# Later and wider-spaced side work in attention, earlier expert choice in the last batch, and twelve output copies on ScalarE

### Which function is being tuned?

```
x: (4, 512, 128), 16 heads of 8, E = 8 experts, D = 128, F = 344
sa, ca, ga, sb, cb, gb = silu(c) @ wmod          # ga, gb kept away from 0
h = layernorm(x) * (1 + ca) + sa
q, k = l2norm(layernorm(h) @ w_q), l2norm(layernorm(h) @ w_k);  v = h @ w_v
m = (0.5 + 0.5*tanh(15*(q@k.T - 0.27))) * gate_q * gate_k    # per head, 512 x 512
x = x + ga * ((m @ v) @ w_o + b_o)
h = layernorm(x) * (1 + cb) + sb
logits = h @ Ws + bs;  top 2 of 8, softmax of the two
x = x + gb * sum over the two experts of weight * ((silu(h@Wg) * (h@Wu)) @ Wd)
```

### What does the change do?

Step numbers of pieces are moved: the fourth projection piece one step later in batches 1 and 2 and two later in batch 0 (the third one later there), in batches 0 to 2 the gate piece three steps later, the transposes of q and k one step later, the logit piece of batches 1 and 2 from step 11 to 9. In batch 3 the rank piece goes from step 9 to 11 and the first tiles' transposes from 12 to 13. VectorE's order before and in batch 3 changes with it: the tile counts go ahead of the h2T copy, the first tile table ahead of the second weight split, and the choice of experts ahead of the last two weight splits; the final scaling of the modulation moves into rounds 11 and 12 of the expert loop. GpSimd stores batch 2's rows before it computes the residual of batch 3. In the expert loop ScalarE makes the last batch's h2T copy and the copies of the first 12 down products, in place of VectorE.

```diff
--- before.py
+++ after.py
@@ -58,17 +58,18 @@
     YRING = 13
     STEPS = QUADS * TT
     HEAT_START = (2, 4, 14, 4, 4)
-    QKV_STEPS = ((2, 3, 4, 5), (0, 1, 3, 4), (0, 1, 3, 4))
+    QKV_STEPS = ((2, 3, 5, 7), (0, 1, 3, 5), (0, 1, 3, 5))
     H_STEP, H1_STEP = 14, 1
-    GATE_STEPS, CSUM0_STEP = (6, 5, 5, 4), 7
-    GT_STEPS, TURN_STEPS = (9, 8, 8), ((10, 11), (9, 10), (9, 10))
+    GATE_STEPS, CSUM0_STEP = (9, 8, 8, 4), 9
+    GT_STEPS, TURN_STEPS = (10, 8, 8), ((11, 12), (10, 11), (10, 11))
     PROJ_STEPS = (0, 2, 2, 1)
     H2T_STEPS = (0, 7, 7, 5)
-    LOGIT_STEPS = (0, 11, 11, 7)
-    RANK_STEPS = (0, 15, 13, 9)
-    TURN_W_STEPS = (0, 15, 13, 8)
+    LOGIT_STEPS = (0, 9, 9, 7)
+    RANK_STEPS = (0, 15, 13, 11)
+    TURN_W_STEPS = (0, 15, 13, 9)
     HEAT_STEPS = ((8, 9, 12, 13, 15), (6, 8, 12, 13), (6, 8, 10, 12, 14), (2, 3, 6, 8, 10, 11, 12, 13, 14, 15))
-    TILE_STEP = 12
+    TILE_STEP = 13
+    SCALAR_EVICTS = 12
     LAST_X1, LAST_CENTER, LAST_NORM, LAST_TURN, LAST_LOGIT, LAST_RANK = 1, 2, 3, 4, 5, 7
     MODS_FIRST = 3
     SPAIRS = 3
@@ -335,7 +336,7 @@
             order.append(key)
 
         def by_scalar(key):
-            return key[0] in ("q", "gate", "mod", "weight") or key in (("h", 0), *(("qkv", 0, tt) for tt in range(TT)))
+            return key[0] in ("q", "gate", "mod", "weight") or key in (("h", 0), ("h2T", B - 1), *(("qkv", 0, tt) for tt in range(TT)))
 
         def freed(*key):
 
@@ -707,8 +708,8 @@
             weights(13)
             weights(14)
             weights(15)
+            store_rows(2, 0, 8)
             residual(3)
-            store_rows(2, 0, 8)
             pad_ids(NK * P, 2)
             norm2(3)
             second_rows(3)
@@ -839,6 +840,13 @@
                 turned(j - 1)
                 if j == LAST_LOGIT + 1:
                     turn_w(B - 1)
+                if j == LAST_TURN:
+                    r = full("h2T", B - 1)
+                    act.wait_ge(ring_full, USE[("logit", B - 2)] + 1)
+                    a.activation(h2T[:].rearrange("p t d -> p (t d)"), r[:], ACT.Copy).then_inc(ring_free_act, 1)
+                if 2 <= j < SCALAR_EVICTS + 2:
+                    act.wait_ge(down_done, j - 1)
+                    a.activation(yv[:, j - 2], y_bank(j - 2)[:, 0:D], ACT.Copy).then_inc(y_ready, 1)
             for i in range(YRING):
                 act.wait_ge(scattered[i], 16 * len(range(i, SLOTS, YRING)))
             for b in range(B):
@@ -1269,13 +1277,13 @@
                 post_h2(b - 1)
                 weights(n + 1)
                 prep_gates(b + 1)
+                post_logit(b - 1)
                 prep_lo(b + 1, 0)
                 weights(n + 2)
                 prep_lo(b + 1, 1)
                 if b + 2 < B:
                     norms_stats(b + 2)
                     norms_center(b + 2)
-                post_logit(b - 1)
                 if b + 2 < B:
                     norms_h(b + 2)
                 largest(b - 1)
@@ -1297,18 +1305,18 @@
             post_x1(B - 2)
             post_center(B - 2)
             post_norm(B - 2)
+            tile_counts(False)
+            running_sum()
             post_h2(B - 2)
             weights(n)
-            weights(n + 1)
-            tile_counts(False)
-            running_sum()
             tile_table(0, FIRST_TILES)
             take_tiles(FIRST_TILES)
+            weights(n + 1)
             post_logit(B - 2)
+            largest(B - 2)
+            choose(B - 2)
             weights(n + 2)
-            largest(B - 2)
             weights(n + 3)
-            choose(B - 2)
             ranks(B - 2)
             addresses(B - 2)
             row_weights(B - 2)
@@ -1316,8 +1324,6 @@
             running_sum()
             tile_table(FIRST_TILES, EARLY - FIRST_TILES)
             take_tiles(EARLY - FIRST_TILES)
-            mod_sizes(1, gqe[:], gv[:])
-            mod_gates(1, gqe[:], gv[:])
 
             def last_post(j):
                 if j == LAST_X1:
@@ -1326,8 +1332,6 @@
                     post_center(B - 1)
                 if j == LAST_NORM:
                     post_norm(B - 1)
-                if j == LAST_TURN:
-                    post_h2(B - 1)
                 if j == LAST_LOGIT:
                     post_logit(B - 1)
                     largest(B - 1)
@@ -1343,6 +1347,10 @@
                     running_sum()
                 if j == LAST_RANK + 3:
                     tile_table(EARLY, LATE)
+                if j == LAST_RANK + 4:
+                    mod_sizes(1, gqe[:], gv[:])
+                if j == LAST_RANK + 5:
+                    mod_gates(1, gqe[:], gv[:])
 
             def x_low(j):
                 dve.wait_ge(turned_hi_ready, max(j + 1, 2))
@@ -1361,7 +1369,7 @@
                                            S[:, j % 2, 1, 0:F], ALU.mult, ALU.mult).then_inc(hid_ready, 1)
                 if j + 2 < SLOTS:
                     x_low(j + 2)
-                if j >= 2:
+                if j >= SCALAR_EVICTS + 2:
                     m = j - 2
                     dve.wait_ge(down_done, m + 1)
                     if m >= YRING:
```

### What does the profiler show before the change?

How to read it: one execution, slowest core, us unless ns; L and a number is a source line. 1 busy time by engine, 2 the same in 40 slices (tenths; PEclk the granted TensorE clock), 3 DMA queues, 4 the chain that set the end, 5 groups by cost and what they waited for, 6 DMA issues and landing times.

```text
span 280.5 us, 6050 instructions
## 1 busy us (share of the span) xinstructions
PE 242.0 (86%) x1663; PEld 138.0 (49%) x1663; DVE 188.2 (67%) x667; ACT 181.0 (65%) x304; POOL 139.9 (50%) x183
## 2 busy tenths in 40 slices
PE   2999889999999999999986598898999999999400
PEld 1454222333234332342332123898998999999300
DVE  7788986776888868945728860888954445454156
ACT  2464869998898978989896287444444455554100
POOL 6405655831556254877671471145777454444500
PEclk9999999999999999999999689999999999999955
DMA  5431336033443453124542221102234332101183
GB/s 121 136 100 32 102 94 169 19 99 95 131 114 90 103 137 93 48 79 131 153 136 59 61 77 41 40 13 64 89 100 108 94 89 65 43 28 40 37 326 123
DMA packets 25687, 25.79 MB, mean 92 GB/s; under 512 B 6152, under 2 KB 18504, under 8 KB 25656
## 3 DMA queue, kind: packets, MB, share of 16 engines
q1 hardware_dynamic: 21704, 19.62, 26.0%
q0 software_dynamic: 2272, 4.72, 5.1%
q10 hardware_dynamic: 1680, 1.07, 1.2%
HBM read 10.75 MB, written 6.78 MB: 62 GB/s over the span
## 4 chain that ended last, share of the span: by engine, by line
PE 60%; DVE 16%; SPq 7%; ACT 6%; issue 6%; DMA 3%; POOL 1%; ACTq 0%; POOLq 0%; DVEq 0%
PE AV L1465 12%; PE S L1597 8%; PE S L1452 6%; ACT tanh L818 4%; SPq L454 4%; SPq L455 3%; PE S L1563 3%; PE AV L1584 3%; PE R L1584 3%; PE R L1395 3%; PE R L1405 3%; PE S L1564 2%; PE S L1565 2%; PE S L1566 2%; PE S L1567 2%
## 5 line engine op out<-in xcount | busy, mean ns | idle before, releaser
L818 ACT ACTIVATE tanh<-S 128x1024 f32<-128x1024 f32 x128 | 121.5, 1044 | 17.8 <-PE S L1452 17.7
L1465 PE MATMUL AV<-tanh,gvz 128*32 128x512 f32 x512 | 71.4, 619 | 0.0
L718 POOL DMA_INDIRECT yrows<-proj,qkT x39 | 37.8, 969 | 30.4 <-DVE proj L1369 26.2
L838 ACT ACTIVATE sg<-S 128x344 f32<-128x344 f32 x39 | 17.8, 457 | 42.6 <-PE S L1568 42.6
L1452 PEld LDWEIGHTS S<-QA,KA 32*128 32x128 f32 x256 | 14.1, 183 | 57.8 <-ACT tanh L818 35.4
L1360 DVE SCALAR_TENSOR_TENSOR hid<-sg,qkT,S 128x344 f32<-128x344 f32 x39 | 22.3, 572 | 28.5 <-ACT sg L838 28.0
L637 POOL DMA_INDIRECT xrows<-h2x,addr x32 | 31.8, 995 | 12.7 <-issue 8.0
L1452 PE MATMUL S<-QA,KA 32*128 32x512 f32 x256 | 36.4, 500 | 1.4 <-ACT tanh L818 0.9
L1597 PE MATMUL S<-wd,hidT 128*128 (+1 forms) x234 | 32.7, 276 | 0.0
L1597 PEld LDWEIGHTS S<-wd,hidT 128*128 128x128 f32 (+1 forms) x234 | 29.2, 192 | 0.2 <-issue 0.2
L555 POOL TENSOR_TENSOR rstd<-ve,mhalf 128x4 f32<-128x4 f32 x8 | 8.4, 1048 | 30.8 <-DVE ve L904 30.6
(11 more groups left out here) (233 smaller groups left out, 454.8 us busy)
## 6 DMA issues: line engine op xcount, KB each, us to landing
QA<-qkT SPq DMA_DIRECT2D x60, 64.0 KB
KA<-qkT SPq DMA_DIRECT2D x60, 64.0 KB
qkT<-xrows SPq DMA_DIRECT2D x39, 66.0 KB, 1.9
wraw<-in_L_ffn_Wg SPq DMA_DIRECT2D x8, 172.0 KB, 2.7
wraw<-in_L_ffn_Wu SPq DMA_DIRECT2D x8, 172.0 KB, 2.4
xin<-in_L_attn_x SPq DMA_DIRECT2D x4, 256.0 KB, 5.5
wd<-in_L_ffn_Wd SPq DMA_DIRECT2D x8, 128.0 KB
room<-yrows SPq DMA_DIRECT2D x4, 256.0 KB, 4.6
```

The lines of the kernel that those rows point to most:

```text
L718: pool.indirect_dma_start(yrows, bass.IndirectOffsetOnAxis(ap=xg.bitcast(I32)[:, j % XRING, D:D + 1], axis=0), yv[:, j % YRING], None).the ...
L818: a.activation(tanh[:, n % 4], S[:, n % SPAIRS], ACT.Tanh, bias=-THRESHOLD * SHARPNESS, scale=SHARPNESS).then_inc(tanh_ready, 1)
L1465: last = mm(AV[32 * lane:32 * lane + 32, :], gvz[:, kt, i, lane], tanh[:, n % 4, lane % 2], start=s == 0, stop=s == STEPS - 1)
```

### How fast was the old version?

| what | value |
|---|---|
| time, median of 3 | 282.78 us |
| profiled execution: its time, its span | 282.26 us, 280.5 us |
| busy: TensorE, VectorE, ScalarE, GpSimd | 242.0, 188.2, 181.0, 139.9 us |
| L818 tanh, 128 times | first starts at 26.5 us, last at 171.7 us; 1044 ns mean of one |
| L1465 values matmul, 512 times | 619 ns mean of one |
| stretch 70 to 105 us | TensorE busy 34.25 us, ScalarE 31.73, granted clock 1.00 |
| stretch 105 to 140 us | TensorE busy 34.13 us, ScalarE 32.37, granted clock 1.00 |
| stretch 147 to 157 us | TensorE busy 4.57 us, ScalarE 6.21, granted clock 0.95 |
| stretch 157 to 165 us | TensorE busy 7.45 us, ScalarE 3.68, granted clock 0.64 |
| stretch 190 to 222 us | TensorE busy 30.71 us, VectorE 20.85, ScalarE 15.48 |
| stretch 222 to 262 us | TensorE busy 39.75 us, VectorE 19.69, ScalarE 20.80 |

### What was predicted before the run?

Attention was taken to run at ScalarE's tanh pace where TensorE feeds it, the expert loop at TensorE's. Sum: 282.8 - 5.9 (batch 3) - 1.2 (expert loop) + 1.1 (batches 1 and 2) = 276.8 us, range 273.8 to 280.5.

### Faster or slower?

Slower: a run takes 4.8% more time than it did.

The kernel after takes 295.06 us (median of 4 runs, 294.79 to 299.03) against 282.43 us for the kernel before (4 runs, 281.83 to 282.94); the ratio is 1.048, 95% interval 1.039 to 1.057. The profiled execution took 295.34 us and spans 293.6 us, where that of before spans 280.5.

A forecast was written before the change was run, and what follows sets the result against it.

The forecast's parts named there:

- The gain in batch 3: Batch 3, rank piece later and choice of experts earlier: gains 5.9 us, 4.96 of empty ScalarE and 0.9 of slow steps.
- The loss in batches 1 and 2: Gate piece behind h2T, same bank: up to 2 us waiting per batch, half hidden; 1.1 us lost in sum.
- the spread of the projections: Batches 1 and 2: projection pieces spread over later steps give back about 0.5 us each.
- the "little" that batch 0 was to cost: Batch 0, step 12: the k transposes may hold up batch 1 a little; no size given.
- The rows at hand: Profile rows cited for batches 1 and 2: VectorE comes to the h2T copy 7.2 us after the last projection copy.
- the case for "slower": Unhidden one-bank waits, 2 to 3 us in three batches, lower clock behind each, batch 1 late: about 285 us; slower 0.06.
- 1.2 us from taking copies off VectorE: First eight expert rounds: VectorE loses up to twelve copies and a 0.69 us copy; small waits go, 1.2 us.
- the 0.76 us wait at round 8: Expert loop, round 8: this wait and small ones like it should go, 1.2 us together.
- the later rounds: Expert loop after the first eight rounds: no such wait to give, so no gain was counted.
- Its third part: Batch 1, within the slower case of about 285 us: it starts late for want of its operands.

### Why was the prediction wrong?

The forecast was 276.8 us, in a range of 273.8 to 280.5, with 0.87 on faster; measured were 295.06 us.

**The main cause.** In batches 1 and 2 the change puts the gate transposes into the step right behind the transposes called h2T (the normalized rows of the batch before, turned), while the last projection comes one step later. All such pieces of TensorE work pass through one PSUM bank in turn, and VectorE copies h2T out of it only after a long chain of its own that starts at the last projection copy (7.2 us). In each of the two batches TensorE stands still for 3.37 us at the gate piece. ScalarE runs dry behind it, and the granted clock falls to the lower level for 6.8 and 13.7 us. With only these two moves put into the kernel before, in batches 1 and 2, it went from 283.17 to 293.37 us. With the gate pieces (and batch 0's value sum) put back at their old steps the changed kernel went from 295.06 to 282.57 us. All moved steps of batches 0 to 2 together cost 18.4 us: with them as before, the changed kernel took 276.67 us.

**The gain in batch 3: mechanism right, size too small.** I counted 5.9 us for a rank piece that no longer waits for the choice of experts: 4.96 us of empty ScalarE and 0.9 of slow steps. The stretch from batch 3's first tanh to the first silu became 7.8 us shorter. The count left out the step before the wait, 3.7 us long in the timeline before and 1.8 after. There ScalarE itself stood 1.6 us for VectorE, for the difference of the two best logits (kernel before):

```profile
153.42 0.20 ACT L779 ACTIVATE th<-dl 128x4 f32<-128x4 f32 x1 [1.63 <-DVE dl L1093]
```

With batch 3's change alone the kernel took 276.69 us against 283.29 on the same chip.

**The loss in batches 1 and 2: the step that failed.** The prediction saw this wait, and priced it as "up to 2 us of waiting in each of the two batches, half of it hidden by scores in stock", with 0.5 us a batch given back by the spread of the projections: 1.1 us in sum. (These terms give 1.0; the last 0.1 can only be the "little" that batch 0 was to cost.) Measured: 7.6 and 9.5 us. Of the 7.6 in batch 1, 3.3 are the two moves with the clock still up, 3.1 the lower clock, and about 1.2 the other moved pieces (transposes, logits and the rank piece, which waits 1.2 us for VectorE).
- The wait. I took the start of VectorE's copy, at about 117 us, for the time at which the bank is free, and moved it by less than the full step. A step is 2.3 us there, and the copy itself 0.7: from 115.57, where the copy started before, that gives 118.6 for its end, against a wish for the bank near 115.1. That is 3.5 us, and the trace shows 3.37. The rows at hand had the right number.
- Hiding. ScalarE had only the scores of one step in stock, two tanh, and then stood still: it worked 7.4 us of the 14 around the first wait. Nothing was hidden: with the two moves alone, in the batch where the clock stayed up, a wait of 3.38 us made the batch 3.3 us longer.
- The clock. I had the lower clock in the case for "slower" alone, though the profile of before showed it right behind a wait, at a mean of 0.64 over 8 us. With the whole change, but the waits filled with idle matmuls that add zeros, the clock stayed up in both batches; they went from 42.5 and 44.6 us to 39.4 and 39.8, so the clock cost 8.0 us. By the Trainium skill, page "TensorE: Matmul & The Clock Gate", section "HAM oscillation — how this bites in real kernels", a matmul kernel that waits between bursts is throttled again and again, and the extra time is half of the time spent at the lower clock. The trace agrees that the clock falls behind waits, though not behind every one; half of 20.5 us would be 10.2 us as an estimate from that page, and the runs gave 8.0 back. That it is less may come from ScalarE setting the pace in parts of those stretches; this was not tested.
- The way back. The spread of the projections does lighten single steps (step 4 went from 2.33 to 1.82 us, step 5 from 2.30 to 2.12), 0.7 us a batch. That was of the forecast size, and it is small beside the rest.

**Batch 0.** I gave its moves no more than "a little". It became 3.1 us longer. The gate transposes and the value sum, now both in step 9, pass through the same bank, the second waits 2.0 us for ScalarE's copy of the first, and a stretch at the lower clock follows (a mean of 0.66 over 49 to 54 us, so 3.4 us): steps 9 to 11 took 4.0 us more. Step 14 took 1.2 us more, with a wait of 1.2 us for a copy of VectorE, and the lighter steps 4 to 6 gave 2.2 us back. No run changed batch 0 alone, so this is read from the timelines.

**The expert loop: right about the rounds, wrong about the end.** I expected 1.2 us from taking copies off VectorE; they lie in rounds 2 to 13 of the loop, not in the first eight as I wrote. Rounds 3 to 14 did become 1.1 us shorter, though the 0.76 us wait at round 8 that I had named stayed (0.73 us). But I took the later rounds as unchanged. Round 15 went from 2.7 to 4.7 us, since tile 17 can't be loaded before the last batch's rows are stored, and that chain did not get shorter. The kernel with batch 3's change and the copies took 276.67 us, that with batch 3's change alone 276.69: in the medians the copies bring nothing.

**The case for slower** named the right mechanism, waits for the one bank with lower clock behind them, and put it at 285 us; all outcomes slower by over 0.5% had a chance of 0.06. Even this was 10 us short. Its third part, a batch 1 that starts late for want of its operands, did not show.

### What carries over to other kernels?

Before moving a piece in an in-order queue that shares one buffer, work out for each pair of neighbours when the buffer is really free: the end of the copy, in the copying engine's own order, after all that the change delays on it. A wait of TensorE that ends ScalarE's supply should be priced twice, once as itself and once as the clock that may fall behind it; here the waits were 6.7 us and the clock cost 8.0. And when a stage gets faster, look for the chain of fixed length that runs beside it (here ranks, row stores, tile load): it takes the gain unless it starts earlier too.

### What did the runs show of the hardware?

- In the kernel before with only the two moves of batches 1 and 2, the same wait of 3.38 us on TensorE was followed by full clock in one batch (mean 1.00 over 20 us) and by the lower clock in the next (0.92 over 21 us), in one execution. In the whole change waits of 3.37 us were followed by 6.8 us and 13.7 us of it. So the cost of a wait of this length is not a fixed number.
- A shorter wait can be enough. In the kernel after with the projections back at their old steps, a wait of 1.62 us in batch 1 was followed by full clock, and one of 1.63 us in batch 2 by 3.4 us of the lower one (0.72 over 124 to 130 us).
- The clock also fell with no wait to speak of. With the change of batch 3 and the copies alone, and batches 0 to 2 as before, TensorE went in batch 1 through the logits and the value sum, small matmuls of 8 and 1 columns, and then:

```profile
88.08 0.36 PE L1430 MATMUL R<-ones,gvsum 128*128 128x1 f32 x2
88.37 1.17 PE L1473 MATMUL AV<-tanh,gvz 128*32 128x512 f32 x8
89.47 0.80 PE L1460 MATMUL S<-QA,KA 32*128 32x512 f32 x4
90.74 1.94 PE L1473 MATMUL AV<-tanh,gvz 128*32 128x512 f32 x8 [0.47 <-issue]
```

  This is TensorE's timeline. In the 8 us before 88 TensorE was busy 7.65 us and the clock was 1.00; from 88 to 95 us it was 0.76. That fall made batch 1 of this kernel 1.5 us longer (36.4 against 34.9). The kernel before runs the same instructions there, and its clock was 1.00 from 88 to 95 us. A high busy share is no promise of the clock.
- Matmuls that add zeros kept the clock up: 15 of them in 3.41 us, and the values behind took 1.07 us, where they took 1.34 (batch 1) and 1.94 us (batch 2) with TensorE standing still.
